# Edge stage of a graph attention layer: a group's logits to exponentials in one iteration, among the preceding group's messages and sums

## The chip, the cores and the metric

The kernel runs on one core of a Trainium2 chip. The metric is the device time in microseconds. The engines are named as in the profile: PE (TensorE, matrix products), DVE (VectorE), ACT (ScalarE), POOL (GpSimd) and SP (SyncE); each takes its instructions in the order of the program, and waits on semaphores that the others raise.

## The reference

A graph attention layer over 6,250 nodes and 100,000 edges (sorted by target), followed by a feed-forward and a mixture of experts. The change touches the attention over edges alone:

```python
a_src = jnp.einsum('nhd,hd->nh', h, att_src)
a_dst = jnp.einsum('nhd,hd->nh', h, att_dst)
e = jax.nn.leaky_relu(a_src[src] + a_dst[dst], NEG_SLOPE)
emax = jax.ops.segment_max(e, dst, num_segments=N)
ee = jnp.exp(e - emax[dst])
denom = jax.ops.segment_sum(ee, dst, num_segments=N)
msg = h[src] * alpha[:, :, None]
agg = jax.ops.segment_sum(msg, dst, num_segments=N)
```

There are 8 heads of 32 values. Softmax runs over the edges of one target node.

## The kernel before, in words

The kernel has four stages, one after the other: nodes (a table of rows with 8 x 33 values and 8 logits for each node goes to memory), edges, the rest of the layer, experts. The change is in the edge stage.

The edges are cut into steps of 256 (two tiles of 128, one edge per partition), each step belonging to one window of 128 target nodes that lies in SBUF (`win`). Eight steps are a group (`GS = 8`, `GT = 16` tiles), and there are 55 groups (`NG`). The windows hold running sums (`win[:, w, 0:AGG]`) and running maxima of the logits, so every step first scales its window's sums by exponentials of the change of the maxima, and then adds its own sums. For one group n the work is:

- POOL gathers the 16 tiles of node rows into one of four buffers (L774), 16 indirect DMAs. It waits for sums that free the buffer of four groups ago.
- ACT copies the logits out of the gathered rows (L861), PE turns them (L923), DVE scans them for the maximum of each run of equal targets (L1067) and masks all but the last of each run (L1069), PE turns the candidates back (L937), and ACT and DVE split them into three bfloat16 parts (L888, L1087, L898, L1092).
- ACT makes the two sets of selection matrices: places by edge (16 small instructions L868 and one L871) and places by node (L874, L878) from rows that SP loads.
- PE selects the candidates of each node (L949, 16 small products of three parts side by side), and DVE runs the node chain (`node_chain`, L977 to L1023): sum of the parts, then for each of the eight windows a copy of the old values (L991) and the new maximum (L994), then ten instructions to three bfloat16 parts of the node values (L999 to L1023).
- PE spreads the node values to the edges (L931, 16 small products), DVE makes the scores (L1075 to L1083), ACT the exponentials of the scores and of the windows' scales in one instruction (L895), and then the wide copy of the selection matrices (L903).
- DVE multiplies the gathered rows by the exponentials in seven messages (L1031): 0, 1 and 2 of four tiles each, 3 to 6 of one tile each. PE makes eight sums (`sum_step`, L962, four passes each, the first one waiting for the wide copy), and DVE scales each window (L1052) and adds its sum (L1056).

Beside this, PE and ACT make one tile of the residual per group (L840, L841, L847), and ACT and DVE split 72 pieces of later stages' weights (L749 and L1153), one or two in a group, which SP loads and stores.

The order before is written out by hand as one loop per engine, with g the group whose scores are made and n = g + 1. DVE's order in an iteration is: the node chain of g, with one step of it put behind each message 3 to 6 and behind each scaling and each adding of group g - 1; low pieces; scan of n; scores of g; and the candidates of n among messages 0, 1 and 2 of g. PE's order: all eight sums of g - 1, with the residual behind the second; turn of the logits of n; edge values of g; turn of the candidates of n; node maxima of n. ACT's: logits, places and pieces of n; residual; candidates of n around the exponentials of g; wide copy of g. So a group takes part in three iterations: logits and candidates in the first; node chain, scores, exponentials and messages 0 to 2 in the second; the other messages and the sums in the third.

Of the kernel before, what the change touches and what calls it, by code (L numbers as in the profile page):

```python
# [10 lines left out]
ALU = mybir.AluOpType  # L11
ACT = mybir.ActivationFunctionType
AX = mybir.AxisListType

P = 128
BIG = 1.0e30
# [4 lines left out]
def build(nc, x, src, dst, gW, att_src, att_dst, g_bias, gW_res, ln1_g, ln1_b, ln2_g, ln2_b,  # L21
# [31 lines left out]
    with ctx:  # L53
# [795 lines left out]
        def edges_act():  # L849
            act.wait_ge(cols_copied, 2 * 3)  # L850
            act.wait_ge(new_ready, 1)
            act.wait_ge(steps_stored, 32)
            act.wait_ge(place_rows_stored, 16)
            for g in range(-1, NG + 1):
                n = g + 1
                if n < NG:
                    gb = gath[n % NGB].rearrange("p (k j) c -> p k j c", j=2)
                    act.wait_ge(gathered[n % NGB], 16 * GT * (n // NGB + 1))
                    if n >= 1:
                        act.wait_ge(asrc_turned, n)  # L860
                    act.copy(asrc[:, :, :, :], gb[:, :, :, AGG:ROW].rearrange("p k j h -> p j k h")).then_inc(asrc_ready, 1)  # L861
                    o16 = onehot16[n % 2]
                    if n >= 2:
                        act.wait_ge(maxima_made, n - 1)
                        act.wait_ge(oh_wide, n - 1)
                    for t in range(GT):
                        k = n * GS + t // 2
                        ins = act.activation(o16[:, t, :], iota16[:, :], ACT.Abs, scale=-1.0, bias=dst_col[:, k, t % 2:t % 2 + 1])  # L868
                    ins.then_inc(act_step, 1)
                    act.wait_ge(act_step, n + 1)  # L870
                    act.activation(o16, o16, ACT.Relu, scale=-1.0, bias=ones[:, 0:1]).then_inc(oh_ready, 1)  # L871
                    oht = onehot_t[n % 2].rearrange("p t n -> p (t n)")
                    act.wait_ge(places_loaded[n % 2], 16 * (n // 2 + 1))
                    act.activation(oht, oht, ACT.Abs, scale=-1.0, bias=iota_col[:, 0:1]).then_inc(oht_step, 1)  # L874
                    for i in pieces_of(n):
                        high_piece(i)
                    act.wait_ge(oht_step, n + 1)
                    act.activation(oht, oht, ACT.Relu, scale=-1.0, bias=ones[:, 0:1]).then_inc(oht_ready, 1)  # L878
                if 0 <= g - 1 < NT:
                    keep_residual(g - 1)  # L880
                if n < NG:
                    values = b_cand[:, EB:EB + P].rearrange("p (j k h) -> p j k h", j=2, k=GS)
                    if n >= 1:
                        act.wait_ge(maxima_made, n)
                    act.copy(cand[:, :, :, 0, HEADS:HEADS + 1],
                             last_col[:, n * GS:(n + 1) * GS, :].rearrange("p k j -> p j k").unsqueeze(3))
                    act.wait_ge(cand_turned, n + 1)
                    act.copy(cand[:, :, :, 0, 0:HEADS], values).then_inc(cand_high, 1)  # L888
                if 0 <= g < NG:
                    act.wait_ge(scale_taken, g + 1)  # L890
                    act.wait_ge(scored, g + 1)
                    if g >= 1:
                        act.wait_ge(weighted, NM * g)
                        act.wait_ge(added, GS * g)
                    act.activation(b_exp, exponent[:, :, :], ACT.Exp).then_inc(weights_ready, 1)  # L895
                if n < NG:
                    act.wait_ge(cand_left, n + 1)
                    act.copy(cand[:, :, :, 1, 0:HEADS], cand_rest[:, :, :, :]).then_inc(cand_middle, 1)  # L898
                if 0 <= g < NG:
                    act.wait_ge(oh_ready, g + 1)  # L900
                    if g >= 2:
                        act.wait_ge(summed, GS * (g - 2) + GS)
                    act.copy(onehot[g % 2], onehot16[g % 2]).then_inc(oh_wide, 1)  # L903

        def edges_pe():
            pe.wait_ge(edge_setup, 1)
            pe.wait_ge(cols_copied, 2 * 3)
            pe.wait_ge(h_kept, NT)
            pe.wait_ge(xnT_ready, KC * NB)
            pe.wait_ge(dve_const, 3)  # L910
            for g in range(-1, NG + 1):
                n = g + 1
                if g >= 1:
                    for k in range(GS):
                        sum_step(g - 1, k)
                        if k == 1 and g - 1 < NT:
                            residual_product(g - 1)
                if n < NG:
                    pe.wait_ge(asrc_ready, n + 1)
                    if n >= 1:  # L920
                        pe.wait_ge(cand_left, n)
                    for j in range(2):
                        ins = pe.transpose(b_asrc[0:HEADS * GS, j * P:(j + 1) * P], asrc[:, j, :, :].rearrange("p k h -> p (k h)"), ident[:, :])  # L923
                    ins.then_inc(asrc_turned, 1)
                if 0 <= g < NG:
                    pe.wait_ge(parts_ready, g + 1)
                    pe.wait_ge(oht_ready, g + 1)
                    if g >= 1:
                        pe.wait_ge(scored, g)
                    for t in range(GT):  # L930
                        ins = pe.matmul(edge_bank(t), onehot_t[g % 2][:, t, :], parts[:, t // 2, :, :].rearrange("p i c -> p (i c)"),  # L931
                                        start=True, stop=True)
                    ins.then_inc(edge_vals, 1)
                if n < NG:
                    pe.wait_ge(masked, n + 1)
                    for j in range(2):
                        ins = pe.transpose(b_cand[:, EB + j * 64:EB + (j + 1) * 64], seg_max[:, j * P:(j + 1) * P], ident[0:64, 0:64])  # L937
                    ins.then_inc(cand_turned, 1)
                if n < NG:
                    o16 = onehot16[n % 2]  # L940
                    pe.wait_ge(oh_ready, n + 1)
                    pe.wait_ge(cand_split, n + 1)
                    if n >= 1:
                        pe.wait_ge(maxima_read, n)
                    if g >= 0:
                        pe.wait_ge(scored, g + 1)
                    for k in range(GS):
                        for j in range(2):
                            ins = pe.matmul(b_ms[:, k * MW:(k + 1) * MW], o16[:, 2 * k + j, :],  # L949
                                            cand[:, j, k, :, :].rearrange("p i c -> p (i c)"), start=(j == 0), stop=(j == 1))  # L950
                    ins.then_inc(maxima_made, 1)
# [14 lines left out]
        def edges_dve():  # L966
# [70 lines left out]
            for g in range(-1, NG + 1):  # L1037
                n = g + 1
                if g >= 0:
                    small = node_chain(g) if g < NG else iter(())  # L1040
                    next(small, None)
                    for k in range(GS if g >= 1 else 0):
                        p, at = g - 1, (g - 1) * GS + k
                        if k < QUART:
                            messages(p, 3 + k)
                            next(small, None)
                        w = window(p, k)
                        acc = win[:, w, 0:AGG]
                        acc_h = acc.rearrange("p (h c) -> p h c", c=HC)
                        if at:  # L1050
                            dve.wait_ge(added, at)
                        t_scaled = step(dve.tensor_tensor(acc_h, acc_h, scale[:, k, :].unsqueeze(2).to_broadcast([P, HEADS, HC]), ALU.mult))  # L1052
                        next(small, None)
                        dve.wait_ge(dve_step, t_scaled)
                        dve.wait_ge(summed, at + 1)
                        dve.tensor_tensor(acc, acc, bank[4 + at % 3][:, 0:AGG], ALU.add).then_inc(added, 1)  # L1056
                        next(small, None)
                    for _ in small:
                        pass
                if n < NG:  # L1060
                    for i in pieces_of(n):
                        low_piece(i)
                    dve.wait_ge(asrc_turned, n + 1)
                    dve.wait_ge(seg_loaded[n % 2], 32 * (n // 2 + 1))
                    if n >= 1:
                        dve.wait_ge(cand_turned, n)
# [21 lines left out]
                if 0 <= g < NG:  # L1088
                    messages(g, 0)
# [905 lines left out]
```

## Time and profile before

| what | value |
|---|---|
| time, median of 3 runs | 2313.43 us (2313.39 to 2314.73) |
| time of the profiled execution | 2312.24 us |
| its span, first to last instruction | 2311.0 us |
| mean granted clock of PE | 0.851 of full speed |
| busy: PE, DVE, ACT, POOL | 1760.4, 1800.4, 1553.3, 1183.4 us |
| edge stage: first gather, last gather | 100.3, 1210.4 us |

Busy times are sums over the span, and stages with different limits lie in them. In rows of the timeline the first number is the start of an instruction, in us from the span's start, and the second how long it took; instructions of one engine can overlap slightly at their ends, so the cost of one in a row of others is the distance from its start to the next one's. An idle time in brackets names what released the engine.

### The profile page before, as it was taken

The numbers are of one execution on the slowest core, as the hardware profiler recorded it, in microseconds if no ns is written. First come the engines' busy times: TensorE is split into PE (matmuls) and PEld (weight loads), VectorE is DVE, ScalarE is ACT, GpSimd is POOL, SyncE is SP. The second block draws the span as 40 slices with busy tenths as digits, with TensorE's granted clock in tenths as the row PEclk, the third lists the DMA queues.
The fourth block names the chain that finished last, engine by engine and source line by source line (L and its number), as shares of the span: only waits on it lengthen the run. The fifth ranks groups of instructions, "written<-read, shape, count | busy, mean of one in ns | idle before, by whom it ended". The sixth has DMA issues, their size and how long they took to land.

```text
span 2311.0 us, 40198 instructions
## 1 busy us (share of the span) xinstructions
PE 1760.4 (76%) x11202; PEld 1505.8 (65%) x11202; DVE 1800.4 (78%) x5534; ACT 1553.3 (67%) x3225; POOL 1183.4 (51%) x1167
## 2 busy tenths in 40 slices
PE   6626666666666666666656799999399999999998
PEld 4514444554445554445544688898399999999997
DVE  7449999999999999999999788887455555555554
ACT  3356777776667776667763687877367777766665
POOL 3277777777777777777770134444222222222223
PEclk9857777777777777777777899999699999999999
DMA  7767766677766677766673223322735346436433
GB/s 228 191 191 214 214 207 203 200 215 214 214 206 202 205 212 215 213 194 204 204 209 121 69 74 98 106 83 75 246 54 120 50 109 160 98 48 156 85 48 37
DMA packets 283217, 357.89 MB, mean 155 GB/s; under 512 B 118629, under 2 KB 227006, under 8 KB 280562
## 3 DMA queue, kind: packets, MB, share of 16 engines
q1 hardware_dynamic: 218578, 202.63, 28.6%
q0 software_dynamic: 63840, 151.61, 26.3%
q8 instruction: 90, 1.47, 0.3%
q10 hardware_dynamic: 576, 1.09, 0.2%
q14 instruction: 133, 1.09, 0.1%
HBM read 464.93 MB, written 95.79 MB: 243 GB/s over the span
## 4 chain that ended last, share of the span: by engine, by line
PE 57%; DVE 26%; issue 8%; POOL 3%; ACT 2%; DMA 2%; DVEq 1%; SPq 0%; ACTq 0%; POOLq 0%
PE bank L962 15%; PE bank L1169 8%; PE bank L1157 8%; PE bank L1158 7%; PE bank L1159 7%; PE bank L1168 4%; DVE edge_mem L1031 3%; DVE win_mem L1056 3%; PE bank L840 2%; DVE edge_sum L1075 2%; POOL edge_mem L774 2%; DVE piece_lo L1153 2%; DVE seg_max L1067 1%; PE bank L841 1%; PE bank L1166 1%
## 5 line engine op out<-in xcount | busy, mean ns | idle before, releaser
L774 POOL DMA_INDIRECT edge_mem<-node_table,src_col x880 | 840.0, 955 | 281.6 <-issue 255.6
L962 PE MATMUL bank<-edge_mem 128*128 128x264 f32 x1760 | 527.1, 462 | 7.3 <-ACT edge_mem L903 4.3
L962 PEld LDWEIGHTS bank<-edge_mem 128*128 128x128 f32 x1760 | 386.1, 226 | 105.1 <-issue 24.0
L1899 POOL DMA_INDIRECT out<-expert_mem,slot_tok x112 | 174.4, 1557 | 489.7 <-DVE expert_mem L1836 469.6
L1886 ACT ACTIVATE expert_mem<-bank,par 128x256 f32<-128x256 f32 x448 | 221.8, 495 | 188.4 <-PE bank L1159 188.2
L1153 DVE TENSOR_TENSOR expert_rounded<-expert_mem,expert_rounded 128x512 fp32r<-128x512 f32 x280 | 193.6, 691 | 195.6 <-ACT expert_rounded L1886 122.9
L1031 DVE TENSOR_TENSOR edge_mem<-edge_mem,bank 128x1056 f32<-128x1056 f32 x385 | 294.2, 776 | 13.9 <-ACT bank L895 13.9
L1169 PE MATMUL bank<-expert_rounded 128*128 128x512 f32 x784 | 278.9, 395 | 0.0
L1157 PE MATMUL bank<-expert_rounded 128*128 128x256 f32 x896 | 255.2, 285 | 27.2 <-DVE expert_rounded L1153 27.2
L868 ACT ACTIVATE edge_mem<-iota,dst_col 128x128 bf16<-128x128 bf16 x880 | 262.8, 387 | 0.0
L1158 PE MATMUL bank<-expert_rounded 128*128 128x256 f32 x896 | 255.0, 285 | 0.0
L1159 PE MATMUL bank<-expert_rounded 128*128 128x256 f32 x896 | 255.0, 285 | 0.0
L1886 ACT ACTIVATE expert_rounded<-bank,par 128x256 fp32r<-128x256 f32 x448 | 222.2, 496 | 0.0
L1168 PE MATMUL bank<-expert_rounded 128*128 128x256 f32 x784 | 218.7, 279 | 0.0
L1056 DVE TENSOR_TENSOR win_mem<-win_mem,bank 128x264 f32 x440 | 187.4, 426 | 15.6 <-PE bank L962 15.2
L1157 PEld LDWEIGHTS bank<-expert_rounded 128*128 128x128 f32 x896 | 173.1, 193 | 27.5 <-issue 25.0
L1052 DVE TENSOR_TENSOR win_mem<-win_mem,bank 128x264 f32 x440 | 187.0, 425 | 2.8 <-issue 0.3
L1158 PEld LDWEIGHTS bank<-expert_rounded 128*128 128x128 f32 x896 | 173.3, 193 | 2.4
L949 PE MATMUL bank<-cand,edge_mem 128*128 128x27 bf16 x880 | 32.3, 186 | 185.9 <-DVE cand L1092 185.9
L1159 PEld LDWEIGHTS bank<-expert_rounded 128*128 128x128 f32 x896 | 173.2, 193 | 0.0
L1169 PEld LDWEIGHTS bank<-expert_rounded 128*128 128x128 f32 x784 | 147.4, 188 | 29.7
L888 ACT CAST cand<-bank 128x128 bf16<-128x128 f32 x55 | 16.1, 292 | 206.8 <-PE bank L937 206.7
(245 smaller groups left out, 4198.5 us busy)
## 6 DMA issues: line engine op xcount, KB each, us to landing
expert_rounded<-split_w SPq DMA_DIRECT2D x114, 2048.0 KB
edge_mem<-step_place SPq DMA_DIRECT2D x55, 512.0 KB, 6.8
split_w<-piece_hi SPq DMA_DIRECT2D x72, 256.0 KB
split_w<-piece_lo SPq DMA_DIRECT2D x72, 256.0 KB
piece_full<-in_L_ffn_W SPq DMA_DIRECT2D x64, 256.0 KB
expert_mem<-expert_rows SPq DMA_DIRECT2D x224, 64.0 KB, 2.9
edge_mem<-node_table,src_col POOLq DMA_INDIRECT x880
node_table<-win_mem SPq DMA_DIRECT2D x12, 544.0 KB, 4.6
```

The source lines that it names most:

```text
L774: pool.indirect_dma_start(gath[g % NGB][:, t, :], None, node_table, bass.IndirectOffsetOnAxis(ap=src_col[:, k, t % 2:t % 2 + 1], axis=0)). ...
L868: ins = act.activation(o16[:, t, :], iota16[:, :], ACT.Abs, scale=-1.0, bias=dst_col[:, k, t % 2:t % 2 + 1])
L962: ins = pe.matmul(bank[4 + at % 3][:, 0:AGG], onehot[g % 2][:, 2 * k + j, :], gath[g % NGB][:, 2 * k + j, 0:AGG], start=(j == 0), stop=(j ...
L1031: dve.tensor_tensor(rows_, rows_, wgt[:, r, :].unsqueeze(3).to_broadcast([P, end - first_, HEADS, HC]), ALU.mult).then_inc(weighted, 1)
L1056: dve.tensor_tensor(acc, acc, bank[4 + at % 3][:, 0:AGG], ALU.add).then_inc(added, 1)
L1153: return eng.tensor_tensor(lo, full, hi.bitcast(F32), ALU.subtract)
L1157: pe.matmul(out_ap, s_hi, m_lo, start=start, stop=False)
L1158: pe.matmul(out_ap, s_lo, m_hi, start=False, stop=False)
L1159: return pe.matmul(out_ap, s_hi, m_hi, start=False, stop=stop)
L1168: pe.matmul(out_ap[:, 0:n], s_lo, high, start=False, stop=False)
L1169: return pe.matmul(out_ap, s_hi, both_, start=False, stop=stop)
L1886: ins = act.activation(d, bank[1 + m % 4][:, 0:SLOT], ACT.Gelu, bias=par[jf % 3][:, 2 * KC + m:2 * KC + m + 1])
```

## The change

The order of the work on ACT, PE and DVE is written anew; the instructions are the same. In iteration i, group n = i goes from logits to exponentials, and group p = i - 1 has all of its messages and sums. The iteration of DVE:

```diff
-            for g in range(-1, NG + 1):
-                n = g + 1
...
+            def both_in_turn(small, *works):
+                for work in works:
+                    for _ in work:
+                        next(small, None)
...
+            nothing = iter(())
+            for q in pieces_of(0):
+                low_piece(q)
+            for i in range(NG + 1):
+                n, p = i, i - 1
+                both_in_turn(nothing, message(p, 0), message(p, 1))
+                segment_maxima(n)
+                both_in_turn(nothing, add_sum(p, 0), add_sum(p, 1))
+                candidates_left(n)
+                both_in_turn(nothing, message(p, 2))
+                candidates_low(n)
+                both_in_turn(nothing, add_sum(p, 2), add_sum(p, 3), message(p, 3))
+                small = node_chain(n) if n < NG else iter(())
+                next(small, None)
+                both_in_turn(small, add_sum(p, 4), message(p, 4), add_sum(p, 5), message(p, 5), message(p, 6))
+                for _ in small:
+                    pass
+                both_in_turn(nothing, add_sum(p, 6), add_sum(p, 7))
+                scores(n)
+                for q in pieces_of(n + 1):
+                    low_piece(q)
```

`add_sum` yields behind the scaling and behind the adding, `message` behind its one instruction; with `nothing` no step of the chain is put between. `segment_maxima`, `candidates_left`, `candidates_low` and `scores` hold the instructions and waits that the old loop had for them (L1063 to L1092). The iterations of PE and ACT:

```diff
+            for i in range(NG + 1):
+                sums(i - 1, 0, 2)
+                turn_logits(i)
+                sums(i - 1, 2, 3)
+                turn_candidates(i)
+                sums(i - 1, 3, 5)
+                node_maxima(i)
+                sums(i - 1, 5, 6)
+                if 0 <= i - 1 < NT:
+                    residual_product(i - 1)
+                sums(i - 1, 6, GS)
+                edge_values(i)
...
+            for i in range(-1, NG):
+                places_of(i + 1, range(0, 6))
+                logits_of(i)
+                places_of(i + 1, range(6, 10))
+                candidates_high(i)
+                places_of(i + 1, range(10, 12))
+                candidates_middle(i)
+                places_of(i + 1, range(12, GT))
+                turned_places(i + 1)
+                if 0 <= i - 1 < NT:
+                    keep_residual(i - 1)
+                exponentials(i)
```

Each of these functions holds the instructions and the waits of the old loops (L857 to L903 and L919 to L951). `sums(g, a, b)` calls `sum_step` for the sums a to b - 1 of group g. `exponentials` makes the exponentials and, right behind them, the wide copy of the places of the same group; `turned_places` has the places by node and the high pieces. POOL's and SP's programs are unchanged.

## Rows read from the trace of the kernel before

**Rows 1.** Table of stretches, columns: us, busy us (instructions) by engine, PE clock, DMA, GB/s.

```profile
600.00:900.00 300.00, 189.69 (x1086) 145.22 (x1086) 283.35 (x923) 209.70 (x400) 227.21 (x240) 0.75 0.71 210
```

**Rows 2.** List of line L1083 (scores' last step): count, ns min/median/max, first and last start.

```profile
L1083 DVE TENSOR_TENSOR exponent<-exponent,edge_sum x55: 291/292/293, 157.3 to 1259.3; 128x128 f32<-128x128 f32 x55
```

**Rows 3.** List of line L774 (gathers), and what POOL sat idle before it for.

```profile
L774 POOL DMA_INDIRECT edge_mem<-node_table,src_col x880: 940/946/1387, 100.3 to 1210.4; - x176
  issue: 255.6, 839
```

**Rows 4.** Timeline of DVE, a middle group: start us, us, line, operation, [idle before].

```profile
706.98 0.68 DVE L1153 TENSOR_TENSOR piece_lo<-piece_full,piece_hi 128x512 fp32r<-128x512 f32 x1
707.59 0.67 DVE L1067 TENSOR_TENSOR_SCAN seg_max<-seg_new,bank 64x256 f32<-64x256 f32 x1
...
708.63 1.00 DVE L1075 TENSOR_REDUCE edge_sum<-bank 128x160 f32<-128x480 f32 x2
...
711.14 1.25 DVE L1031 TENSOR_TENSOR edge_mem<-edge_mem,bank 128x1056 f32<-128x1056 f32 x1 [0.25 <-ACT bank L895]
712.31 0.29 DVE L1092 TENSOR_TENSOR cand<-cand_rest,cand 128x128 bf16<-128x128 f32 x1
712.51 2.41 DVE L1031 TENSOR_TENSOR edge_mem<-edge_mem,bank 128x1056 f32<-128x1056 f32 x2
...
716.00 0.42 DVE L1031 TENSOR_TENSOR edge_mem<-edge_mem,bank 128x264 f32<-128x264 f32 x1
...
717.36 0.42 DVE L1031 TENSOR_TENSOR edge_mem<-edge_mem,bank 128x264 f32<-128x264 f32 x1
```

**Rows 5.** Timeline of DVE, the last group, with no next one.

```profile
1259.25 0.29 DVE L1083 TENSOR_TENSOR exponent<-exponent,edge_sum 128x128 f32<-128x128 f32 x1
...
1260.00 3.92 DVE L1031 TENSOR_TENSOR edge_mem<-edge_mem,bank 128x1056 f32<-128x1056 f32 x4 [0.45 <-ACT bank L895]
...
1269.29 0.43 DVE L1052 TENSOR_TENSOR win_mem<-win_mem,bank 128x264 f32 x1
...
1272.36 0.43 DVE L1052 TENSOR_TENSOR win_mem<-win_mem,bank 128x264 f32 x1
```

**Rows 6.** Timeline of PE, the last group's first sums.

```profile
1261.83 1.69 PE L962 MATMUL bank<-edge_mem 128*128 128x264 f32 x3 [4.32 <-ACT edge_mem L903]
```

**Rows 7.** Chain that ended last, a middle group's sums: start us, us, what.

```profile
713.29 3.77 PE bank L962 x8
...
719.01 5.55 PE bank L962 x24
```

**Rows 8.** Table of stretches, at the last group's first sums (PE clock is 0.50).

```profile
1261.80:1264.00 2.20, 2.17 (x5) 1.76 (x6) 2.20 (x4) 0.00 (x0) 0.00 (x0) 0.50 0.39 124
```

**Rows 9.** Timeline of PE, turn of the logits in a middle group.

```profile
704.10 0.38 PE L923 MATMUL bank<-ident,asrc 128*64 128x128 f32 x2
```

**Rows 10.** Timeline of ACT, the 16 places of a group.

```profile
713.23 4.78 ACT L868 ACTIVATE edge_mem<-iota,dst_col 128x128 bf16<-128x128 bf16 x16
```

**Rows 11.** Timeline of DVE, the first group, whose node chain has no company.

```profile
135.67 0.67 DVE L1067 TENSOR_TENSOR_SCAN seg_max<-seg_new,bank 64x256 f32<-64x256 f32 x1
...
139.43 0.38 DVE L981 TENSOR_REDUCE max_sum<-bank 128x72 f32<-128x216 f32 x1 [0.77 <-PE bank L949]
...
140.52 0.17 DVE L991 COPY old<-win_mem 128x16 f32 x1 [0.25 <-DVE newm L985]
...
146.23 0.22 DVE L999 TENSOR_TENSOR newm<-newm,old 128x64 f32<-128x64 f32 x1
...
148.47 0.29 DVE L1023 TENSOR_TENSOR parts<-rest,parts 128x128 bf16<-128x128 f32 x1
```

**Rows 12.** DMA issues on the page: KB each, us from issue to landing.

```profile
edge_mem<-step_place SPq DMA_DIRECT2D x55, 512.0 KB, 6.8
```

**Rows 13.** List of line L971, the load of the window word.

```profile
L971 DVEq TENSOR_LOAD <-win_word x55: 300/313/1605, 138.4 to 1241.3; - x55
```

**Rows 14.** Timeline of ACT, copy of the first group's logits.

```profile
125.52 0.30 ACT L861 COPY asrc<-edge_mem 128x128 f32<-128x128 f32 x1 [28.37 <-DMA edge_mem<-node_table,src_col]
```

More of the change, by code:

```diff
@@ L853, in edges_act @@
             act.wait_ge(place_rows_stored, 16)
-            for g in range(-1, NG + 1):
-                n = g + 1
[L856 to L903, printed above, removed]
@@ new lines, in turned_places @@
+        def turned_places(n):
+            if n >= NG:
+                return
+            oht = onehot_t[n % 2].rearrange("p t n -> p (t n)")
+            act.wait_ge(places_loaded[n % 2], 16 * (n // 2 + 1))
+            act.activation(oht, oht, ACT.Abs, scale=-1.0, bias=iota_col[:, 0:1]).then_inc(oht_step, 1)
+            for q in pieces_of(n):
+                high_piece(q)
+            act.wait_ge(oht_step, n + 1)
+            act.activation(oht, oht, ACT.Relu, scale=-1.0, bias=ones[:, 0:1]).then_inc(oht_ready, 1)
@@ new lines, in exponentials @@
+        def exponentials(n):
+            if n < 0:
+                return
+            act.wait_ge(scale_taken, n + 1)
+            act.wait_ge(scored, n + 1)
+            if n >= 1:
+                act.wait_ge(weighted, NM * n)
+                act.wait_ge(added, GS * n)
+            act.activation(b_exp, exponent[:, :, :], ACT.Exp).then_inc(weights_ready, 1)
+            act.wait_ge(oh_ready, n + 1)
+            if n >= 2:
+                act.wait_ge(summed, GS * (n - 2) + GS)
+            act.copy(onehot[n % 2], onehot16[n % 2]).then_inc(oh_wide, 1)
@@ L910, in edges_pe @@
             pe.wait_ge(dve_const, 3)
[L911 to L951, printed above, removed]
@@ new lines, in edges_pe, with sums @@
+            for i in range(NG + 1):
[10 more added lines that the diff above has]
+                edge_values(i)
+        def sums(g, first_, end):
+            for k in range(first_, end):
+                if g >= 0:
+                    sum_step(g, k)
@@ new lines, in node_maxima @@
+        def node_maxima(n):
+            if n >= NG:
+                return
+            o16 = onehot16[n % 2]
+            pe.wait_ge(oh_ready, n + 1)
+            pe.wait_ge(cand_split, n + 1)
+            if n >= 1:
+                pe.wait_ge(maxima_read, n)
+                pe.wait_ge(scored, n)
+            for k in range(GS):
+                for j in range(2):
+                    ins = pe.matmul(b_ms[:, k * MW:(k + 1) * MW], o16[:, 2 * k + j, :],
+                                    cand[:, j, k, :, :].rearrange("p i c -> p (i c)"), start=(j == 0), stop=(j == 1))
+            ins.then_inc(maxima_made, 1)
@@ L953, in sum_step, with edge_values @@
+        def edge_values(n):
+            if n >= NG:
+                return
+            pe.wait_ge(parts_ready, n + 1)
+            pe.wait_ge(oht_ready, n + 1)
+            if n >= 1:
+                pe.wait_ge(scored, n)
+            for t in range(GT):
+                ins = pe.matmul(edge_bank(t), onehot_t[n % 2][:, t, :], parts[:, t // 2, :, :].rearrange("p i c -> p (i c)"),
+                                start=True, stop=True)
+            ins.then_inc(edge_vals, 1)
         def sum_step(g, k):
@@ new lines, in add_sum @@
+            def add_sum(g, k):
+                if g < 0:
+                    return
+                at = g * GS + k
+                w = window(g, k)
+                acc = win[:, w, 0:AGG]
+                acc_h = acc.rearrange("p (h c) -> p h c", c=HC)
+                if at:
+                    dve.wait_ge(added, at)
+                t_scaled = step(dve.tensor_tensor(acc_h, acc_h, scale[:, k, :].unsqueeze(2).to_broadcast([P, HEADS, HC]), ALU.mult))
+                yield
+                dve.wait_ge(dve_step, t_scaled)
+                dve.wait_ge(summed, at + 1)
+                dve.tensor_tensor(acc, acc, bank[4 + at % 3][:, 0:AGG], ALU.add).then_inc(added, 1)
+                yield
```

139 lines of the change are left out of this document (86 added, 53 removed).

## The prediction, made before the changed kernel was run

> **What bounds the kernel now.** I read the table of stretches first. In the edge stage VectorE (DVE) is busy 283.35 of 300 us [rows 1]; TensorE, ScalarE (ACT) and POOL are each busy for less. Next, the list of one line gives the pace: the last instruction of a group's scores starts at 157.3 us for the first and at 1259.3 for the last of 55 groups [rows 2], so 1102.0 / 54 = 20.41 us a group. POOL stands close behind: a gather takes 0.946 us and is followed by 255.6 / 839 = 0.305 us of issue [rows 3], so 16 of them need 20.0 us. DVE's own work is 0.944 x 20.4 = 19.3 us a group. So the stage runs within 2% of the gathers' pace, and what can still be won inside a group is some 0.4 us; what can be lost has no such bound. The rest of this is one question: how long does DVE, in its new order, need from the first message of one group to the first message of the next?
>
> **The change, part by part.** No arithmetic is added or removed: the DVE, ACT and PE instructions and all DMAs are those of before. What changes is the order on three engines, and with it what each in-order engine stands waiting for, and what small dependent work lies between large work. I follow DVE from the start of message 0 of group p (time 0); n = p + 1 is the group whose logits become exponentials in the same iteration.
>
> *Messages 0 and 1, then the scan.* A large message takes 711.14 to 712.31, 1.17 us [rows 4], so DVE has done both at 2.34. The scan needs the turned logits, and in the new PE order these stand behind sums 0 and 1. In the last group of before, which has no other work between, the first sum starts 1.83 us after the first message (1260.00 to 1261.83, released by ACT's widening of the places [rows 5, 6]). Eight product passes are two sums: 3.77 us in the chain, against 5.55 for 24 later on, which is 0.47 or 0.231 us a pass [rows 7]. Which price holds? In the last group PE had been idle for 4.32 us [rows 6], and the first sums ran at a granted clock of 0.50, the lower level of 1.2 GHz [rows 8]. In the new order PE is idle from the end of the edge values (23.7 below) through the scores, the exponential and the widening to the next sum 0 (27.6 + 1.83), 5.7 us and longer than that, so I take 3.77. The two transposes take 0.38 [rows 9], with the scan's start 0.43. The scan starts at 1.83 + 3.77 + 0.43 = 6.03: DVE waits 3.7 us where before nothing waited, since the turn stood behind the sums of a group whose DVE work was still going on. Everything of DVE is queued behind this wait. (ACT's logits copy isn't what is late: six places at 4.78 / 16 = 0.30 [rows 10] and the copy end at about 3.9.)
>
> *To the node chain.* Scan and mask 1.04 (707.59 to 708.63) [rows 4]. Sums are then added with nothing between: in the last group three such steps take 1269.29 to 1272.36, 1.02 each [rows 5], as scaling and adding depend on each other. Two: 9.11. Candidates left about 0.20 (as 712.31 to 712.51 for the like shape), message 2 1.17, candidates low 0.20: 10.68. Two adds and message 3 (0.34: its length of 0.42 less the 0.08 by which a large message's 1.25 exceeds its step): 13.06. The high candidates are back in time (sum 2 ends at 7.9, and turn and copy take some 0.9), and sum 4, which needs message 2 (10.6), and the node maxima end at 12.2 at the high clock and 13.1 at the low one; so no wait is added here, with nothing to spare at the low clock.
>
> *The node chain.* From the maxima to the first copy 1.09 (139.43 to 140.52) [rows 11]. In the new order only seven of the chain's later steps lie beside other work (two adds, three small messages). One small message, one add and three steps take 716.00 to 717.36, 1.36 [rows 4]; twice that and 0.42 for the last message with a step are 3.14: 17.29. The last four copies and maxima come alone. In the first group, which had no sums to lie beside, eight such pairs take 140.52 to 146.23, 0.714 each, and the rest of the chain 146.23 to 148.47, 2.24 [rows 11]. So 2.86 + 2.24 + 0.29 (its last instruction): 22.68. Before, nearly all of these steps lay between adds and messages, at (1.36 - 3 x 0.34) / 3 = 0.11 us each.
>
> *To the next exponentials.* Adds 6 and 7 2.04: 24.72; their sums are done by 21.4 even at the low clock (sum 5 at 15.0, the residual's passes some 2.6, two sums 3.8), and the edge values lie hidden under them. Scores: L1075 to the message is 2.51 (708.63 to 711.14) [rows 4], of which 0.75 is the last score to the message (1259.25 to 1260.00) [rows 5]; so 1.76 to the last score: 26.48. Then 0.75 for the exponential, 27.23, or, with one low piece below it (0.29, then 706.98 to 707.59, 0.61), 27.38, with two 27.99. The code deals 72 pieces over 53 groups, two of them ahead of the first interval, so of the 54 intervals 32 have one, 19 two and 3 none: 1489 us, a mean of 27.6.
>
> *Edits at nothing.* ACT has 209.70 / 300 of 20.41 us of work in a group [rows 1], 14.3 us, and in the new order all but the exponential and the widening lies ahead of the scores. POOL's gathers need 20.0 of 27.6 and stay ahead. SP issues the loads that it did; the rows of places land in 6.8 us [rows 12] and are needed about 13 us into the iteration: if that cover went, ACT would be late and the difference would fall on the exponential. The load of the window word (0.3 us, once 1.6 [rows 13]) moves from behind two large messages to behind an add and a small message, some 0.76 us: between 0 and 0.85 a group, and I take 0, as 0.3 is far nearer the median.
>
> *Ends and sum.* The new order gains at the start: the scan of group 0 no longer waits for a low piece that ACT makes behind its places. It can follow the logits copy at 125.52 [rows 14] by about 1.1; scan to parts is 12.80 (135.67 to 148.47) [rows 11], edge values about 1.2, scores 2.5: first message at 143.3. The last iteration, without a next group, takes some 14.7. So 143.3 + 1489 + 14.7 = 1647, against the last add's end at about 1273.3 now: +374 us. The profiled execution is 2312.24 us (span 2311.0), 1.2 below the median of 2313.43. The sum is 2686 on its own time, **2687** on the median's.
>
> **A rule against the row.** What the rows say is that dependent instructions cost more than the same ones with others between: 1.02 against twice 0.34 for an add [rows 4, 5], 0.714 against twice 0.11 for a copy and maximum [rows 4, 11]. The Trainium skill, VectorE: DVE Perf Modes, section "The DRAIN you can't avoid", says that a semaphore after every operation of a chain costs nothing extra over one at the end. By that the chain alone would be as cheap as in company, and the forecast too long; the rows above disagree. The rival below prices it.
>
> **Rivals.**
> - *High clock:* sums 0 and 1 at 0.231. They end at 3.68, the logits copy at 3.9 is then last, the scan starts near 4.3: 1.75 less, 54 x 1.75 = 95: **2592**. For it: the sums are spread over more of the iteration. Against: the idle stretch before them is longer than the one that led to 0.50 [rows 6, 8].
> - *Dependence is free:* six adds at 0.68 (-2.0), four pairs at 0.22 (-2.0), the tail of ten instructions at 0.14 (-0.8): 4.8 less, 259 us: **2428**. Against: rows 5 and 11 are the same code. This is the time that the Trainium skill's rule above would lead to.
> - *Faster, at the gathers' pace:* DVE's 19.3 us of work fit below POOL's 20.0; if DVE didn't stand at the scan and in the chain, the pace would be 20.0 and the shorter pipeline a gain: 143.3 + 54 x 20.0 + 14.7 = 1238, **2278** with 1.2 for the median. The point that decides is (1273.3 - 143.3 - 14.7) / 54 = 20.65 us a group. It needs 6.9 of the 8 us of new waits to vanish.
> - *Slower yet:* the load of the window word lies bare, 0.85 a group: +46, **2733**. Against: it wasn't last before any maxima.
> - *No change:* the order is rewritten in full on all three engines, so the new waits can't fail to appear; only a chance sum near 20.65 would give it.
>
> **Numbers.** Forecast 0.74 (its own range 2645 to 2730: 0.8 us a group either way), high clock 0.10, slower yet 0.09, dependence free 0.03, gathers' pace 0.03, no change 0.01. The range takes in the forecast, the high clock and the bare load, from 2585 to 2740; the two left out hold 0.07. A measurement of this kernel can tell some 0.2% from no change. Faster 0.03, same 0.01, slower 0.96.
>
> **What would show it.** In the changed profile: the scores' list runs from about 143 with a step near 27.6; DVE idle before the scan, released by PE's turn of the logits, about 3.7 us in 54 places; the adds at 1.02 and the last four copies at 0.7; sums 0 and 1 at 0.47 a pass; POOL idle on PE's sums instead of issue. A scan wait of 2 us means the high clock. A step under 21 us, or waits of DVE before the scan under 1 us, would make the forecast wrong.

## The result, and the profile after

The changed kernel takes 2663.72 us (median of 8 runs, 2661.09 to 2665.34), the kernel before 2313.41 us (8 runs, 2310.13 to 2315.05). The ratio is 1.1516, with a 95% interval of 1.1504 to 1.1529. The profiled execution took 2662.48 us (span 2661.2).

First the table of stretches of the changed kernel, over the same 300 us as [rows 1], and over a middle group's first two sums. Its columns are those of [rows 1].

```profile
600.00:900.00 300.00, 160.16 (x817) 108.79 (x815) 230.37 (x703) 160.75 (x301) 168.01 (x179) 0.75 0.56 157
799.60:803.30 3.70, 3.69 (x9) 2.71 (x10) 1.08 (x1) 3.25 (x12) 0.00 (x0) 0.50 0.87 301
```

DVE, busy for 283 us of this stretch before, is busy for 230; every other engine does less too. No engine is full: DVE waits for others, and for its own preceding instruction, as shown below. The second line puts the first sums at a granted clock of 0.50, the lower level of 1.2 GHz.

The list of single lines of the changed kernel shows the pace and two waits: the scores' last step (L1150), the scan (L1121) and the gathers (L774). Under a line stands what its engine sat idle for, in us and times.

```profile
L1150 DVE TENSOR_TENSOR exponent<-exponent,edge_sum x55: 291/292/293, 147.7 to 1608.0; 128x128 f32<-128x128 f32 x55
...
L1121 DVE TENSOR_TENSOR_SCAN seg_max<-seg_new,bank x55: 677/679/680, 132.1 to 1588.3; 64x256 f32<-64x256 f32 x55
  PE bank L966: 192.2, 55
...
L774 POOL DMA_INDIRECT edge_mem<-node_table,src_col x880: 940/946/1242, 99.0 to 1548.7; - x176
  PE bank L966: 364.9, 50
  issue: 252.2, 828
```

The scores run from 147.7 to 1608.0: 1460.3 / 54 = 27.04 us a group, against 20.41 before [rows 2]. DVE waits 192.2 / 55 = 3.49 us at each scan for PE's turn of the logits (L966), a wait that [rows 4] does not have. POOL, whose gathers were followed by nothing but issue [rows 3], now stands 364.9 us for PE. By the program it holds a group's gathers for earlier turns and node maxima too, not only for the sums that free the buffer; the row names the turn of the logits. This costs nothing here: ACT never sits idle before its logits copy (L900).

The timeline of DVE, a middle group of the changed kernel, from the first message of group p to that of the next (798.27 to 825.32), against [rows 4]:

```profile
798.27 2.41 DVE L1082 TENSOR_TENSOR edge_mem<-edge_mem,bank 128x1056 f32<-128x1056 f32 x2
803.94 0.68 DVE L1121 TENSOR_TENSOR_SCAN seg_max<-seg_new,bank 64x256 f32<-64x256 f32 x1 [3.26 <-PE bank L966]
...
804.99 0.41 DVE L1097 TENSOR_TENSOR win_mem<-win_mem,bank 128x264 f32 x1
...
806.81 0.28 DVE L1128 TENSOR_TENSOR cand_rest<-bank,cand 128x128 f32<-128x128 f32 x1
...
808.38 0.42 DVE L1097 TENSOR_TENSOR win_mem<-win_mem,bank 128x264 f32 x1
...
810.54 0.38 DVE L1032 TENSOR_REDUCE max_sum<-bank 128x72 f32<-128x216 f32 x1
...
811.85 0.17 DVE L1042 COPY old<-win_mem 128x16 f32 x1 [0.23 <-DVE newm L1036]
...
814.76 0.42 DVE L1082 TENSOR_TENSOR edge_mem<-edge_mem,bank 128x264 f32<-128x264 f32 x1
815.13 0.17 DVE L1045 TENSOR_TENSOR win_mem<-win_mem,newm 128x8 f32 x1
815.97 0.37 DVE L1042 COPY old<-win_mem 128x16 f32 x1 [0.67 <-DVE win_mem L1045]
...
816.87 0.17 DVE L1042 COPY old<-win_mem 128x16 f32 x1 [0.32 <-DVE win_mem L1045]
...
817.56 0.17 DVE L1042 COPY old<-win_mem 128x16 f32 x1 [0.32 <-DVE win_mem L1045]
...
818.67 0.22 DVE L1050 TENSOR_TENSOR newm<-newm,old 128x64 f32<-128x64 f32 x1
...
820.98 0.42 DVE L1097 TENSOR_TENSOR win_mem<-win_mem,bank 128x264 f32 x1
...
822.81 1.01 DVE L1142 TENSOR_REDUCE edge_sum<-bank 128x160 f32<-128x480 f32 x2
...
824.51 0.29 DVE L1150 TENSOR_TENSOR exponent<-exponent,edge_sum 128x128 f32<-128x128 f32 x1
824.72 0.68 DVE L1230 TENSOR_TENSOR piece_lo<-piece_full,piece_hi 128x512 fp32r<-128x512 f32 x1
825.32 1.25 DVE L1082 TENSOR_TENSOR edge_mem<-edge_mem,bank 128x1056 f32<-128x1056 f32 x1
```

Each starting time less the one before it is a term of the predicted sum, for an interval that ends with one low piece. The last column is the mean over all 54 intervals, with none, one or two pieces:

| stretch | predicted | this group | mean of 54 |
|---|---|---|---|
| message 0 to scan | 6.03 | 5.67 | 5.90 |
| scan and mask | 1.04 | 1.05 | 1.06 |
| two adds | 2.04 | 1.82 | 1.82 |
| candidates, message 2 | 1.57 | 1.57 | 1.57 |
| two adds, message 3 | 2.38 | 2.16 | 2.25 |
| head of the node chain | 1.09 | 1.31 | 1.23 |
| chain in company | 3.14 | 4.12 | 3.82 |
| four pairs alone | 2.86 | 2.70 | 2.56 |
| rest of the chain | 2.53 | 2.31 | 2.28 |
| adds 6, 7 | 2.04 | 1.83 | 1.83 |
| scores | 1.76 | 1.70 | 1.70 |
| to the message (one piece; mean: all) | 0.90 | 0.81 | 1.02 |
| sum | 27.38 | 27.05 | 27.04 |

The predicted mean, with its pieces, was 27.57 (1489 / 54).

Why the scan is late stands in the timeline of PE of the changed kernel, the same group and the next one:

```profile
799.61 3.86 PE L1013 MATMUL bank<-edge_mem 128*128 128x264 f32 x8 [5.43 <-ACT edge_mem L933]
803.26 0.64 PE L966 MATMUL bank<-ident,asrc 128*64 128x128 f32 x2
...
827.09 3.88 PE L1013 MATMUL bank<-edge_mem 128*128 128x264 f32 x8 [5.15 <-ACT edge_mem L933]
```

PE is idle 5.43 us for ACT's wide copy, then takes 3.86 us for the eight passes of sums 0 and 1, and only then the turn. The turned logits had been copied early enough, as the timeline of ACT of the changed kernel shows:

```profile
124.91 2.00 ACT L887 ACTIVATE edge_mem<-edge_mem,iota_col 128x2048 bf16<-128x2048 bf16 x1 [22.79 <-DMA edge_mem<-step_place]
...
130.98 0.28 ACT L900 COPY asrc<-edge_mem 128x128 f32<-128x128 f32 x1
...
797.23 0.33 ACT L929 ACTIVATE bank<-exponent 128x192 f32<-128x192 f32 x1 [8.60 <-DVE exponent L1150]
797.50 1.88 ACT L933 CAST edge_mem<-edge_mem 128x2048 f32<-128x2048 bf16 x1
...
801.24 0.28 ACT L900 COPY asrc<-edge_mem 128x128 f32<-128x128 f32 x1
```

The copy at 801.24 is over by 801.52, and the turn starts at 803.26. The first two lines belong to the start of the stage, and are taken up in the section on the prediction.

### The profile page after: what moved, and what is told of

It is laid out like the page before. It is cut to its first block, busy times and chain, and to the rows that moved or that the text cites. A ratio compares the mean times of both kernels' runs of the same rounds, so it can differ in the third digit from the quotient of the medians.

```text
span 2661.2 us, 40198 instructions
## 1 busy us (share of the span) xinstructions
PE 1843.5 (69%) x11202; PEld 1505.8 (57%) x11202; DVE 1876.3 (71%) x5534; ACT 1561.2 (59%) x3225; POOL 1176.8 (44%) x1167
## 3 DMA queue, kind: packets, MB, share of 16 engines
q14 instruction: 134, 1.09, 0.1%
q10 hardware_dynamic: 576, 1.09, 0.1%
## 4 chain that ended last, share of the span: by engine, by line
PE 43%; DVE 36%; issue 9%; ACT 5%; DVEq 3%; DMA 1%; SPq 1%; POOL 1%; ACTq 0%; POOLq 0%
PE bank L1013 10%; PE bank L1246 7%; PE bank L1234 6%; PE bank L1235 6%; PE bank L1236 6%; DVE win_mem L1097 5%; DVE win_mem L1101 5%; ACT edge_mem L933 4%; PE bank L1245 3%; DVE old L1042 3%; DVE win_mem L1045 3%; DVEq L1042 2%; DVE edge_mem L1082 2%; DVE edge_sum L1142 2%; DVE seg_max L1121 1%
## 5 line engine op out<-in xcount | busy, mean ns | idle before, releaser
L774 POOL DMA_INDIRECT edge_mem<-node_table,src_col x880 | 833.2, 947 | 627.9 <-PE bank L966 364.9
L1013 PE MATMUL bank<-edge_mem 128*128 128x264 f32 x1760 | 642.5, 507 | 456.3 <-ACT edge_mem L933 286.5
L1013 PEld LDWEIGHTS bank<-edge_mem 128*128 128x128 f32 x1760 | 399.0, 247 | 605.2 <-ACT edge_mem L933 293.3
L929 ACT ACTIVATE bank<-exponent 128x192 f32<-128x192 f32 x55 | 18.4, 335 | 504.2 <-DVE exponent L1150 504.2
L876 ACT ACTIVATE edge_mem<-iota,dst_col 128x128 bf16<-128x128 bf16 x880 | 279.7, 389 | 4.9
L1000 PE MATMUL bank<-parts,edge_mem 128*128 128x48 bf16 x880 | 44.8, 214 | 223.9 <-DVE parts L1074 223.9
L1234 PEld LDWEIGHTS bank<-expert_rounded 128*128 128x128 f32 x896 | 172.4, 192 | 28.1 <-issue 25.7
L1000 PEld LDWEIGHTS bank<-parts,edge_mem 128*128 128x128 bf16 x880 | 37.6, 116 | 251.7 <-DVE parts L1074 251.7
L1235 PEld LDWEIGHTS bank<-expert_rounded 128*128 128x128 f32 x896 | 172.6, 193 | 2.4
L1121 DVE TENSOR_TENSOR_SCAN seg_max<-seg_new,bank 64x256 f32<-64x256 f32 x55 | 37.3, 679 | 192.2 <-PE bank L966 192.2
```

What stands on the lines that cost most here:

```text
L774: pool.indirect_dma_start(gath[g % NGB][:, t, :], None, node_table, bass.IndirectOffsetOnAxis(ap=src_col[:, k, t % 2:t % 2 + 1], axis=0)). ...
L1013: ins = pe.matmul(bank[4 + at % 3][:, 0:AGG], onehot[g % 2][:, 2 * k + j, :], gath[g % NGB][:, 2 * k + j, 0:AGG], start=(j == 0), stop=(j ...
L1234: pe.matmul(out_ap, s_hi, m_lo, start=start, stop=False)
L1235: pe.matmul(out_ap, s_lo, m_hi, start=False, stop=False)
```

## The experiments

My theory: the 6.63 us a group are two things of about equal size, DVE's wait at the scan for PE's two sums at the lower clock, and small dependent DVE instructions that now stand alone. Rivals: the scan's wait would only move elsewhere if removed; PE's clock is not its cause; dependent work is free and the whole loss is the wait. The pace of each kernel is read from the scores' list, (last start less first) / 54. Runs e1 to e4 shared a chip with a run of the kernel before at 2310.51 us, e5 to e7 with seven runs of it at 2312.97 (median). Each of e1 to e6 ran once, e7 four times.

### Turn ahead of the sums (e1)

```diff
             for i in range(NG + 1):
-                sums(i - 1, 0, 2)
                 turn_logits(i)
+                sums(i - 1, 0, 2)
                 sums(i - 1, 2, 3)
```

> The turn of the logits goes ahead of sums 0 and 1 in PE's order; nothing else changes. My theory: what costs is that two sums at the low clock (1.9 us each) and the small products of the next group share one in-order engine, so the wait only moves. The turn now stands for ACT's logits copy, which ends about 3.9 us after the first message; sum 0 can start only then, at 4.4 instead of 1.8, sums 0 to 2 end near 10, the turn of the candidates stands behind them, and DVE gets the candidates at 10.7 instead of 8.9: 1.8 us a group more, about 2760 us, with DVE idle before the adds 0 and 1 and before the candidates instead of before the scan. Rival, that the place of the turn alone is the cause: the scan starts at 4.4 instead of 6.1 and all behind it with it, 1.7 us a group less, about 2570 us.

Measured: 2679.12 us, (1623.2 - 148.6) / 54 = 27.31 us a group, 0.27 more than the changed kernel. The sign is the theory's, the size, 1.8, is not. Timeline of PE, a middle group of e1:

```profile
810.30 0.63 PE L966 MATMUL bank<-ident,asrc 128*64 128x128 f32 x2 [7.30 <-ACT asrc L900]
810.73 4.31 PE L1013 MATMUL bank<-edge_mem 128*128 128x264 f32 x12
```

Table of stretches of e1, along these sums:

```profile
810.70:812.20 1.50, 1.50 (x6) 1.19 (x5) 1.19 (x3) 0.88 (x4) 0.94 (x1) 0.50 0.86 279
...
813.20:815.00 1.80, 1.80 (x8) 1.20 (x7) 0.89 (x3) 0.00 (x0) 1.19 (x3) 0.86 0.84 309
```

I had charged the low price for all three sums behind the turn. Here 12 passes take 4.31 us, where 12 at 0.47 would be 5.6: the granted clock is 0.50 at first and 0.86 over the last of them. The scan's wait falls to 108.0 / 55 = 1.96 us, but PE now starts its sums later, behind ACT's logits copy, and DVE waits for those sums (46.6 us in all) and for the candidates (55.4) instead: 210.0 us for the three together, against 192.2. Exchanging the two on PE alone won nothing here; the wait went to what came second.

### Logits copied before the wide copy, turn first (e2)

```diff
-                places_of(i + 1, range(0, 6))
-                logits_of(i)
-                places_of(i + 1, range(6, 10))
+                places_of(i + 1, range(0, 10))
+                if i < 0:
+                    logits_of(0)
...
             act.activation(b_exp, exponent[:, :, :], ACT.Exp).then_inc(weights_ready, 1)
+            if n + 1 < NG:
+                logits_of(n + 1)
             act.wait_ge(oh_ready, n + 1)
...
-                sums(i - 1, 0, 2)
                 turn_logits(i)
+                sums(i - 1, 0, 2)
```

> ACT copies the next group's logits right behind the exponential, ahead of the wide copy, and PE turns them ahead of sum 0, so the scan finds them ready. My theory: the wait before the scan (3.5 us a group) is gone, but the turn of the candidates still stands behind sums 0 to 2 at the low clock (three times 1.9 from 2.0, ending near 7.6), so DVE waits there instead: candidates at 8.4 instead of 8.9, 0.5 us a group less, about 2635 us (2615 to 2660). Rival, that the wait before the scan is worth its own length: 3.4 us a group less, about 2480 us.

Measured: 2587.72 us, (1532.9 - 149.6) / 54 = 25.62 us a group: between the two, below the theory's range. The scan no longer waits. Single lines of e2, the first of the candidates on DVE and the adds, each with what DVE sat idle for:

```profile
L1130 DVE TENSOR_TENSOR cand_rest<-bank,cand x55: 290/291/293, 135.9 to 1516.1; 128x128 f32<-128x128 f32 x55
  ACT cand L913: 78.3, 55
...
L1103 DVE TENSOR_TENSOR win_mem<-win_mem,bank x440: 428/428/431, 154.7 to 1547.3; 128x264 f32 x147
  PE bank L1015: 45.6, 90
```

Of 192.2 us of scan waits, 123.9 (78.3 + 45.6) are back as waits for the turn of the candidates and for sums 0 and 1. So the wait is not for one transposition, but for all of PE's late products. The theory had the three sums at the low clock throughout. In 26 of 51 groups of e2 they were (12 passes in 5.55 to 5.65 us, the granted clock 0.50 and 0.53 along one of them), in the others the clock rose under way (4.4 to 4.7 us).

### The clock held (e4)

```diff
                 sums(i - 1, 6, GS)
+                hold_clock(i, 6)
                 edge_values(i)
+                hold_clock(i, 9)
+
+        def hold_clock(i, times):
+            if 2 <= i < NG:
+                pe.wait_ge(added, i * GS - 2)
+                for _ in range(times):
+                    pe.matmul(bank[4 + i * GS % 3][:, AGG:512], ident[:, :], Wres[:, 0, 0:512 - AGG], start=True, stop=True)
```

`hold_clock` makes products into unused columns of a bank, which nobody reads, so the outputs don't change. e5 and e7 have such products too.

> Idle PE makes 6 products of 248 columns ahead of the edge values and 9 behind them, whose result nobody reads, so that it isn't idle before sum 0; nothing else changes. My theory: sums 0 and 1 then run at the high clock (0.23 instead of 0.47 us a pass), end near 3.6 instead of 5.6, ACT's logits copy at 3.9 is then last, the scan starts at about 4.4: 1.7 us a group less, about 2572 us. Rival, that the low clock isn't what delays the scan, or that the added products stand in the way of the edge values or of sum 0: no change, 2664 us, or more. The output is that of the reference.

Measured: 2566.95 us, (1515.2 - 146.4) / 54 = 25.35 us a group, as the theory had it. The timelines of PE and ACT and the table of stretches of e4:

```profile
804.94 5.34 PE L960 MATMUL bank<-Wres,ident 128*128 128x248 f32 x18
810.45 2.02 PE L1021 MATMUL bank<-edge_mem 128*128 128x264 f32 x8 [0.17 <-ACT edge_mem L933]
812.41 0.41 PE L974 MATMUL bank<-ident,asrc 128*64 128x128 f32 x2
```

```profile
812.08 0.28 ACT L900 COPY asrc<-edge_mem 128x128 f32<-128x128 f32 x1
```

```profile
600.00:900.00 300.00, 222.92 (x1233) 164.79 (x1234) 247.77 (x749) 175.21 (x328) 178.55 (x190) 0.97 0.59 169
```

With PE kept busy in its idle time the eight passes take 2.02 us instead of 3.86, and the granted clock of the stretch is 0.97 instead of 0.75. The scan's wait falls to 100.7 / 55 = 1.83 us, by 1.66; the pace by 1.69. What PE's clock costs the change is thus some 1.7 us of the 6.63. What is left of the scan's wait is ACT's logits copy, as the theory had it: it ends at 812.36, and the turn starts 0.05 us later, as it does in nearly every group of e4.

### Both at once (e5)

The edits of e2, with `hold_clock(i, 6)` ahead of the edge values and again behind them, and two more such products behind the turn.

> The early copy and turn of the logits together with PE held at the high clock by products that nobody reads (6 ahead of the edge values, 6 behind them, 2 behind the turn). My theory: each of the two alone left a wait standing (ACT's copy, or three sums at the low clock ahead of the candidates); together the scan follows message 1 at once and sums 0 to 2 end at 4.8 us, so the candidates come at 5.5: the wait of 3.5 us becomes 0.3, 3.2 us a group less than the changed kernel, about 2490 us. What is left above the kernel before, 3.4 us a group, is then the work of DVE that stands alone. Rival, that both remove the same 1.7 us: about 2567 us. The output is that of the reference.

Measured: 2495.53 us, (1437.8 - 150.6) / 54 = 23.84 us a group, within 6 us of the theory. DVE waits nowhere for the scan, 19.6 us in 37 times for the candidates and 9.5 us in 16 times for sums. So 27.04 - 23.84 = 3.20 us a group was the wait on PE and on the logits copy that PE turns. The other 23.84 - 20.41 = 3.43 us are left with hardly a wait on another engine: they should be DVE's small dependent work. Part of it shows as idle time: before the chain's copies DVE stands 74.5 us for the maximum before, against 2.3 us in the kernel before.

### The order before, with the node chain alone (e6)

In the kernel before, the chain's steps after the first few are taken out from among the messages and adds, and run behind them:

```diff
                             messages(p, 3 + k)
-                            next(small, None)
+                            if k < 2:
+                                next(small, None)
...
-                        next(small, None)
+                        if k < 2:
+                            next(small, None)
```

with the same condition at the step behind the add.

> The kernel before, in which only the first two adds take steps of the node chain between them; the other steps stand alone behind the adds, as in the changed kernel. The rest of the old order stays, so the scan, the candidates and the exponential wait for nothing new. My theory, that dependent instructions cost more alone: adds 2 to 7 and messages 5 and 6 6.5 us, nine steps at 0.35 3.1, the rest of the chain 2.2, together 11.9 where the kernel before needs 8.2 from message 5 to the last part: 3.7 us a group more, 200 us, about 2510 us (2480 to 2540). Rival, that they cost the same alone: about 2312 us. With the wait before the scan, 3.5 us, this would make up the 6.6 us a group that the change cost.

Measured: 2520.01 us, (1467.3 - 158.3) / 54 = 24.24 us a group, 3.83 above [rows 2]. Timeline of DVE in e6, a copy and maximum alone and the next copy:

```profile
806.89 0.18 DVE L991 COPY old<-win_mem 128x16 f32 x1 [0.33 <-DVE win_mem L994]
807.11 0.17 DVE L994 TENSOR_TENSOR win_mem<-win_mem,newm 128x8 f32 x1
807.60 0.21 DVE L991 COPY old<-win_mem 128x16 f32 x1 [0.33 <-DVE win_mem L994]
```

Timeline of DVE in the kernel before, the same instructions between a scaling, an adding and a message, within [rows 4]:

```profile
716.41 0.42 DVE L1052 TENSOR_TENSOR win_mem<-win_mem,bank 128x264 f32 x1
716.82 0.41 DVE L991 COPY old<-win_mem 128x16 f32 x1
716.93 0.43 DVE L1056 TENSOR_TENSOR win_mem<-win_mem,bank 128x264 f32 x1
717.27 0.17 DVE L994 TENSOR_TENSOR win_mem<-win_mem,newm 128x8 f32 x1
```

A pair takes 807.60 - 806.89 = 0.71 us in e6, as the chain of the first group does [rows 11], without any of the change's other edits. In company the next instruction starts 0.11 us after the copy (716.82 to 716.93) and 0.09 us after the maximum (717.27 to 717.36). This part alone, put into the kernel before, costs what e5 left over, within 0.4 us a group, and DVE stands 75.2 us before the copies, as in e5. The rival that dependence is free falls with it. The Trainium skill, VectorE: DVE Perf Modes, section "The DRAIN you can't avoid", says that in a chain of operations a semaphore after each costs nothing over one at the end. Taken, as in the prediction's rival, to mean that a chain costs the same alone as in company, this would have left e6 at 2312, and it came out 207 us above. The trace disagrees with that use of it; it doesn't test the sentence itself, as the chain keeps its semaphores in all these runs. In these rows each copy stands 0.33 us for the maximum before it, while in the kernel before other work fills such gaps, so the chain gets dearer by losing its company.

### The chain in company, adds 6 and 7 included (e3)

```diff
-                both_in_turn(small, add_sum(p, 4), message(p, 4), add_sum(p, 5), message(p, 5), message(p, 6))
+                both_in_turn(small, add_sum(p, 4), message(p, 4), add_sum(p, 5), message(p, 5), message(p, 6), add_sum(p, 6), add_sum(p, 7))
                 for _ in small:
                     pass
-                both_in_turn(nothing, add_sum(p, 6), add_sum(p, 7))
                 scores(n)
```

> Adds 6 and 7 go ahead of the rest of the node chain and take four of its steps between them, so fewer steps of the chain and fewer adds stand alone; in return nothing lies under the edge values. My theory, that dependent instructions cost more alone than in company: two copies and maxima cost 0.22 instead of 0.70 a pair, and the adds take in the rest, 1.4 us less; the edge values lie bare, 0.84 more; 0.56 us a group less, about 2634 us. Rival, that company makes no difference and the semaphores in a chain are free: only the bare edge values remain, 0.84 us a group more, about 2709 us.

Measured: 2666.62 us, (1610.7 - 146.8) / 54 = 27.11 us a group: between the two, and no different from the changed kernel as far as one run tells. The time alone decides nothing; the timeline of DVE in e3 does:

```profile
815.98 0.42 DVE L1082 TENSOR_TENSOR edge_mem<-edge_mem,bank 128x264 f32<-128x264 f32 x1
...
820.31 0.23 DVE L1050 TENSOR_TENSOR newm<-newm,old 128x64 f32<-128x64 f32 x1
...
823.53 1.02 DVE L1142 TENSOR_REDUCE edge_sum<-bank 128x160 f32<-128x480 f32 x2 [0.91 <-PE bank L1000]
```

From the last message to L1050 this takes 4.33 us, with both adds in it. In the changed kernel it takes 818.67 - 814.76 = 3.91, and the adds 1.83 more, 5.74 together; so company saves 1.4 us in this group. It is one of the changed kernel's dear ones: over 54 groups the means are 4.34 against 3.45 + 1.83 = 5.28, so 0.94 saved and not the 1.4 of the theory. Both mechanisms are there: what company saves is paid again at the scores, which now wait 0.91 us (50.4 / 55 = 0.92 on the mean) for the edge values that adds 6 and 7 had covered.

### The order before, with the clock held (e7)

`hold_clock(g, 4)` ahead of the edge values and `hold_clock(g, 6)` ahead of the node maxima, in the kernel before.

> The kernel before, with 4 products that nobody reads ahead of the edge values and 6 ahead of the node maxima, so that PE keeps the high clock for its first sums. Theory: DVE's waits for a sum (0.4 us in a group of the trace) go, a group falls from 20.4 us to the gathers' 20.0, and the time to about 2290 us; less than that isn't to be had, as POOL then bounds. Rival, that those waits lie beside time that the gathers need anyway: no change, 2312 us. The output is that of the reference.

Measured: 2294.89 us (median of 4, 2294.63 to 2296.72), ratio to the kernel before 0.9925 (0.9908 to 0.9941): a gain of under 1%, but outside the interval, and so the shortest time of all these kernels. The pace is (1242.5 - 154.9) / 54 = 20.14 us. Table of stretches of e7, and its gathers:

```profile
600.00:900.00 300.00, 251.32 (x1404) 187.79 (x1405) 286.78 (x948) 217.94 (x410) 227.40 (x239) 0.93 0.71 210
...
L774 POOL DMA_INDIRECT edge_mem<-node_table,src_col x880: 942/946/1454, 97.9 to 1203.7; - x176
  issue: 258.7, 849
```

The clock goes from 0.75 [rows 1] to 0.93. DVE's waits for a sum before its adds, 15.2 us in the kernel before, fall to 0.9, and the pace gains 0.27 us a group. It is now 0.14 above the gathers' 20.0.

## Why the prediction was right, and where its sizes were off

The forecast was 2687, the time is 2663.72. On the profile's own time the stage's last add ends at 1622.76 where the sum had 1647: 24 us less. The two mechanisms were as forecast. That the total came so close is in part luck: errors of opposite sign cancelled. On the mean of 54 the terms that were too small lack 0.84 us a group, and those that were too large hold 1.38 too much.

- **The scan's wait: right.** 3.49 us measured, 3.7 predicted, in all 55 places and on the releaser named. The passes went at 0.48 us a piece (3.86 / 8) and at a clock of 0.50; e4 shows by experiment that the clock was what set that price, and that 1.7 of the 3.5 us go with it.
- **Small dependent work alone: right.** Pairs take 0.70 us. e5 splits the loss into 3.20 us for the waits and 3.43 for the rest, and e6 finds 3.83 for such work by itself.
- **Sum 0: too late behind two pieces.** I counted 1.83 us from the message, as in a row where nothing lay between exponential and message. But sum 0 hangs on the wide copy, which follows the exponential. With two low pieces in front, the message starts later and the sum does not: the wide copy starts at 797.50, message 0 at 798.27, sum 0 at 799.61, 1.34 after it. The scan comes at 5.67 behind two pieces, 6.08 (825.32 to 831.40) behind one. Two low pieces, which I added in full, are partly hidden: some 0.4 us in 19 intervals.
- **Adds: 0.2 us too dear for each pair.** I took 1.02 for every add; a pair with something independent behind it costs 1.82 (804.99 to 806.81), as its last instruction is overlapped: three pairs, 0.65 in this group and 0.55 on the mean.
- **The chain: too cheap in company, too dear alone.** The stretch in company took 3.82 us on the mean where I had 3.14. Its steps with other work behind them did cost the 0.1 us taken from before. But the last of them, the maximum behind message 6, has its own dependent copy next (815.13 to 815.97): 0.84 in this group, 0.53 on the mean, and I had charged it as company. The first copy, 0.13, I had left out, and the adds and messages between took 0.37 each, not 0.34. Against this the four pairs took 2.56 for 2.86, since no copy stands behind the last, and the rest of the chain 2.28 for 2.53. The mean step is 27.04 for 27.57: 29 us less over 54 intervals.
- **The start: 5.2 us late.** First message at 148.47, not 143.3 (the parts named add up to 143.1). I let the scan of group 0 follow its logits at 125.52 [rows 14]; but in the new order ACT stands ahead of that copy, 22.79 us for the rows of places (the timeline of ACT above), and then, from 124.91 to 130.98, makes 6.1 us of wide instructions, a piece and six places. The cover that I named for that load exists in the middle of the stage, not in its first group. The last iteration took 14.04 us (1608.72 to 1622.76) for 14.7.
- Together: +5.2 - 28.8 - 0.7 = -24.3.
- **The rivals.** Dependence is free: no, by e6. High clock: no, the scan's wait is 3.49 and not below 2. Bare window word: no; the load has a median of 0.304 us and DVE's idle time in front of the chain's first step is 2.3 us over 44 groups. Gathers' pace: e5, with nearly all waits on PE gone, still takes 23.84 a group, far above 20.65.

In the experiments I missed sizes where the steps of several engines meet: in e1, and in half of e2's groups, the clock rose earlier than charged, and in e2 the adds waited too. What stays open is how much of e5's 3.43 us is the chain and how much the adds without company; e6 moves both. DVE's idle time before the copies (74.5 / 55 = 1.35 us a group) is the chain's for certain.

## What to carry to other kernels

Before an in-order queue is rearranged, write down for the engine that is nearly full what lies between each pair of its dependent instructions: here a copy and a maximum cost about 0.2 us among independent work and 0.70 alone. A wait on another engine's product is to be charged at that engine's clock after the idle time that the new order itself makes. And an engine that is idle in short stretches may be worth keeping busy with products that nobody reads, if the work behind the idle time is on the path.

## What the runs showed of the hardware that I had not expected

- Products that nobody reads, on an engine that was idle anyway, were worth 97 us in the changed order (2663.72 to 2566.95) and 18 us in the order before (2312.97 to 2294.89): eight passes fell from 3.86 to 2.02 us, with the granted clock at 0.97 instead of 0.75.
- In e1 the granted clock rose within the first three sums (12 passes in 4.31 us), while in the changed kernel the first eight passes were all slow (3.86 us) and the stretch that holds them stands at 0.50. In e2 12 passes took 4.4 to 4.7 us in 25 of 51 groups and 5.55 to 5.65 in the others. So the order of PE's work moved the rise, and even within one order it was not fixed: a price per pass taken from another order holds only with bounds.
